# Regrouping the expert choice from tiles 5-7 and 8-10 to 5-8 and 9-10, and reordering the handover from attention to experts

## What was changed

The third group of the choice becomes tiles 5 to 8 and the fourth 9 and 10. On VectorE the index of the first five tiles (rows_ahead) and the first copy of gate and up weights (copy_gu(0, 0)) move ahead of the scaling of tile 10, and locate(2) moves ahead of hidden(0). On GpSimd scatter(5) goes ahead of load(3), and scatter(7) ahead of load(4). On ScalarE rows_of(0, 0) and logits_out(8) move ahead of exponent(2), and the scalings of tiles 6, 7 and 8 move up. On TensorE turn(0, 0) moves ahead of route_rows(8), turn_kept(9) behind the first gate, and rank(2) ahead of the first up product.

```diff
--- before.py
+++ after.py
@@ -55,7 +55,7 @@
 NV = 3
 LAST = 10
 GROUPS = ((0, 3), (3, 6), (6, NT))
-CHOICES = ((0, 4), (4, 5), (5, 8), (8, NT))
+CHOICES = ((0, 4), (4, 5), (5, 9), (9, NT))
 AHEAD = CHOICES[1][1]
 NA = -(-(2 * AHEAD * W - E * (SLOT - 1)) // (2 * SLOT))
 CAP = B * Q
@@ -836,15 +836,15 @@
                     residual(9)
                     stat2(9)
                     aggr2(9)
+                    rows_ahead()
+                    weights_in(dve)
+                    dve.wait_ge(p1d, of(NT - 1))
+                    copy_gu(0, 0)
                     scale(10)
                     eps2(9)
-                    rows_ahead()
                     norm2(9)
                     residual(10)
                     second_norm(10)
-                    weights_in(dve)
-                    dve.wait_ge(p1d, of(NT - 1))
-                    copy_gu(0, 0)
                     shifted(2)
                     norm2(10)
                     softmax(2)
@@ -852,8 +852,8 @@
                     targets(0, 0)
                     targets(1, 1)
                     copy_gu(1, 1)
+                    locate(2)
                     hidden(0)
-                    locate(2)
                     shifted(3)
                     copy_gu(2, 0)
                     targets(2, 0)
@@ -1148,12 +1148,13 @@
                     add_norm(9)
                     add_norm(10)
                     load(2, 0)
+                    scatter(5)
                     load(3, 1)
-                    scatter(5)
                     scatter(6)
+                    scatter(7)
                     load(4, 0)
                     put(0, 0)
-                    for t in range(7, NT):
+                    for t in range(8, NT):
                         scatter(t)
                     put(1, 1)
                     load(5, 1)
@@ -1394,31 +1395,31 @@
                     rescale(9)
                     logits_out(7)
                     rows_turned(8)
+                    rows_of(0, 0)
+                    logits_out(8)
                     exponent(2)
-                    logits_out(8)
                     rescale(10)
-                    rows_of(0, 0)
                     rows_turned(9)
                     weights_in(act)
                     silu(0, 0)
                     logits_out(9)
                     weighed(5)
+                    weighed(6)
                     rows_turned(10)
                     rows_of(1, 1)
                     copy_dn(0, 0)
-                    weighed(6)
                     silu(1, 1)
                     logits_out(10)
                     hid_turned(0)
+                    weighed(7)
                     exponent(3)
-                    weighed(7)
                     rows_of(2, 0)
                     copy_dn(1, 1)
                     silu(2, 0)
                     hid_turned(1)
+                    weighed(8)
                     copy_dn(2, 0)
                     rows_of(3, 1)
-                    weighed(8)
                     silu(3, 1)
                     weighed(9)
                     hid_turned(2)
@@ -1820,17 +1821,17 @@
                     project_out(10)
                     route_rows(7)
                     turn_kept(8)
+                    turn(0, 0)
                     route_rows(8)
-                    turn(0, 0)
-                    turn_kept(9)
                     pe.wait_ge(routed, 1)
                     weights_in(pe)
                     e = expert(0)
                     gate(0, 0, e)
+                    turn_kept(9)
+                    pe.wait_ge(oed, of(10))
+                    rank(2)
                     route_rows(9)
                     up(0, 0, e)
-                    pe.wait_ge(oed, of(10))
-                    rank(2)
                     turn_kept(10)
                     turn(1, 1)
                     e_last, e = e, expert(1)
```

## The computation

```python
def _L0_ffn_ref(x, ln_gamma, ln_beta, router_w, gate_up_w, down_w):
    xn = _layernorm(x, ln_gamma, ln_beta)
    xf = xn.reshape(-1, D)
    logits = jnp.clip(xf @ router_w.T, -CLAMP, CLAMP)
    e = jnp.exp(logits - jnp.max(logits, axis=-1, keepdims=True))
    probs = e / (jnp.sum(e, axis=-1, keepdims=True) + ROUTER_EPS)
    probs = jnp.clip(probs, ROUTER_EPS, 1.0)
    topk_p, topk_i = jax.lax.top_k(probs, TOP_K)          # TOP_K = 2 of 8
    dense_gate = jnp.zeros((N, N_EXPERTS)).at[jnp.arange(N)[:, None], topk_i].add(topk_p)
    for eid in range(N_EXPERTS):
        xe = xf * dense_gate[:, eid:eid + 1]
        gate, up = jnp.split(xe @ gate_up_w[eid].T, 2, axis=-1)   # 512 each
        out = out + (silu(gate) * up) @ down_w[eid].T
    return x + out

h = h + _L0_attn_ref(_layernorm(h), ...)
h = h + _L0_ffn_ref(_layernorm(h), ...)
h = h + _L1_attn_ref(_layernorm(h), ...)
h = h + _L1_ffn_ref(_layernorm(h), ...)
```

## The kernel as it stood

| what | before |
|---|---|
| median of 3 runs (lowest to highest) | 518.35 us (516.05 to 520.7) |
| profiled execution, its time | 519.23 us |
| profiled execution, its span | 517.4 us |
| TensorE busy, share of the span | 460.2 us, 89% |
| VectorE, ScalarE, GpSimd busy | 56%, 43%, 47% |
| first gate matmul of the experts starts | 164.44 us |
| second gate starts | 174.61 us |
| TensorE done with the fifth tile of expert rows (idle 5.73 us after it) | 202.1 us |
| VectorE, index of the first five tiles (rows_ahead, L715 to L725) | 154.20 to 156.36 us |
| GpSimd, first scatter of tile 5; last scatter of tile 10 starts | 175.55 us; 198.52 us |

### Its profile

How to read it: one execution, slowest core, us unless ns; L and a number is a source line. 1 busy time by engine, 2 the same in 40 slices (tenths; PEclk the granted TensorE clock), 3 DMA queues, 4 the chain that set the end, 5 groups by cost and what they waited for, 6 DMA issues and landing times.

```text
span 517.4 us, 11068 instructions
## 1 busy us (share of the span) xinstructions
PE 460.2 (89%) x3828; PEld 270.2 (52%) x3829; DVE 291.4 (56%) x906; ACT 223.6 (43%) x501; POOL 241.2 (47%) x356
## 2 busy tenths in 40 slices
PE   5899999998966996899999999179999999899997
PEld 4566666665653442344444444045667665466564
DVE  1345677768777476133333332246787778474753
ACT  0344545456531762233333333045655664435331
POOL 3021234444886576333333332373544348139894
PEclk9999999989865798799999999779999999899999
DMA  8755599950122122111111110320300000000000
GB/s 310 292 218 194 196 287 293 260 225 2 38 54 102 36 72 59 47 43 41 41 41 41 41 42 20 119 62 20 136 2 3 3 2 1 1 12 20 23 19 24
DMA packets 19956, 44.51 MB, mean 86 GB/s; under 512 B 4781, under 2 KB 8419, under 8 KB 18756
## 3 DMA queue, kind: packets, MB, share of 16 engines
q1 hardware_dynamic: 13924, 35.54, 21.1%
q0 software_dynamic: 5984, 8.34, 5.6%
HBM read 27.48 MB, written 16.42 MB: 85 GB/s over the span
## 4 chain that ended last, share of the span: by engine, by line
PE 73%; issue 7%; DVE 7%; POOL 5%; DMA 4%; ACT 3%; SPq 0%; POOLq 0%; DVEq 0%; ACTq 0%
PE psum L1742 14%; PE psum L1561 10%; PE psum L1885 7%; PE psum L1781 7%; PE psum L1540 6%; PE psum L1609 5%; PE psum L1648 4%; PE psum L1934 3%; POOL expert_inputs L1086 3%; PE psum L1620 3%; PE psum L1669 3%; PE psum L1767 2%; PE psum L1586 2%; DMA expert_inputs<-work,chosen_sb 2%; PE psum L1732 1%
## 5 line engine op out<-in xcount | busy, mean ns | idle before, releaser
L1742 PE MATMUL psum<-w_gu,work 128*64 x176 | 89.8, 635 | 3.3 <-ACT work L1335 2.3
L1742 PE MATMUL psum<-work 128*64 128x512 f32 x176 | 89.8, 635 | 0.0
L1561 PE MATMUL psum<-wqkv_sb,work 128*111 128x256 f32 (+1 forms) x176 | 70.0, 525 | 1.2 <-issue 0.6
L1034 POOL TENSOR_TENSOR work<-work 111x512 f32<-111x512 f32 x22 | 28.9, 1316 | 62.3 <-DVE work L529 39.1
L1113 POOL DMA_INDIRECT expert_outputs<-work,dst_u x22 | 27.3, 1240 | 63.5 <-DVE work L787 57.4
L1028 POOL TENSOR_TENSOR rstd<-veps,halfneg 111x2 f32<-111x2 f32 x22 | 16.5, 748 | 71.0 <-DVE veps L582 67.8
L1885 PE MATMUL psum<-w_gu 128*111 128x512 f32 x88 | 42.8, 609 | 1.4 <-ACT w_gu L1461 1.4
L1341 ACT ACTIVATE work<-psum 128x512 f32<-128x512 f32 x22 | 13.1, 596 | 70.1 <-PE psum L1767 70.0
L1781 PE MATMUL psum<-w_dn,work 128*64 x176 | 42.6, 385 | 0.8 <-ACT work L1341 0.8
L1742 PEld LDWEIGHTS psum<-w_gu,work 128*64 128x64 f32 x176 | 22.6, 143 | 39.2 <-issue 37.1
L1781 PE MATMUL psum<-work 128*64 128x256 f32 x176 | 42.6, 385 | 0.0
(11 more groups left out here) (190 smaller groups left out, 998.3 us busy)
## 6 DMA issues: line engine op xcount, KB each, us to landing
expert_inputs<-work SPq DMA_DIRECT2D x1, 9509.0 KB, 42.9
w_gu<-gate_up SPq DMA_DIRECT2D x9, 1024.0 KB, 5.8
w_dn<-down SPq DMA_DIRECT2D x9, 512.0 KB, 7.3
w_gu<-patches SPq DMA_DIRECT2D x11, 333.0 KB, 3.0
work<-expert_outputs SPq DMA_DIRECT2D x10, 224.0 KB, 2.8
wqkv_sb<-wqkv SPq DMA_DIRECT2D x2, 768.0 KB, 6.2
out<-w_gu SPq DMA_DIRECT2D x10, 111.0 KB
w_gu<-tok_w SPq DMA_DIRECT2D x2, 384.0 KB, 4.3
```

The costliest lines, as they stand in the source:

```text
L1034: P.tensor_tensor(cosd[s], cosd[s], sind[s], ALU.add).then_inc(rad, 1)
L1561: mm = T.matmul(b_[0:W, 0:w_], xnT[s][:, c * W:(c + 1) * W], wqkv_sb[:, c, o:o + w_], start=c == 0, stop=c == 1)
L1742: mm = T.matmul(b_[r0:r0 + SLOT, :], exT[s][:, c * ROWS + r0:c * ROWS + r0 + SLOT], w_, start=c == 0, stop=c == 1)
```

## On the chip

Run time went up by 0.79%.

| what | before | after |
|---|---|---|
| median, all timed executions | 518.91 us (20) | 522.63 us (20) |
| lowest to highest | 516.05 to 524.53 us | 520.24 to 526.88 us |
| ratio to before, 95% interval | | 1.0079 (1.0061 to 1.0098) |
| median of the executions' mean granted TensorE clock | 0.940 (31 later ones) | 0.938 |
| profiled execution: time, span | 519.23, 517.4 us | 525.02, 523.2 us |

The account below looks back on a forecast made before the run. Bound by the sixth expert tile's load, waiting until tiles 5 to 10 are scattered. +1.3 us, less 0.3 at scatter 9 and some for the clock, made about +0.5: 518.8 us, between 514.3 and 522.3; within 1%: 0.83.

Parts of the forecast that it names:

- a sum of +0.5 us: Whole kernel: +1.3 us, less 0.3 us at scatter 9 and some for a clock rising earlier, about +0.5 us.
- the size of the stall: VectorE ahead of tile 10's scaling: index 2.16 us and first weight copy against 2.29 idle, scaling slips about 2.1 us.
- the second gate 1.3 us later: TensorE, second gate of the experts: starts some 1.3 us later, after TensorE waits for the third choice's ranking.
- 0.3 us less waiting ahead of tile 9's scatter: GpSimd: scatter 9 waits 0.3 us less, taken off the +1.3 us.
- something won by a clock that rises earlier: TensorE: an unsized gain from a clock that rises earlier, taken off the sum.
- The first gate didn't come sooner: TensorE: first gate could start about 1.5 us sooner, its load no longer sharing DMA engines with the next layer's weights.
- The wait for the ranks: TensorE ahead of the first up product: waits 1 to 2 us for the third choice's ranking; choice ends 168.7, not 167.4.
- its rival: Second gate and up: ranking wait keeps the clock low, 4.8 us more, 523.1 us; slower in all given 0.08.
- scattering tiles 5 to 8 sooner would win nothing: GpSimd: these scatters start about 3 us earlier, but tile 9's still needs ScalarE's TensorE-paced scaling; last scatter and load stay.
- The 3.68 us of the gate behind that load: TensorE, sixth tile: eight gate matmuls at half clock take 3.68 us instead of 1.94; forecast to stay.

## Looking back

### Why the prediction was wrong

The forecast was 518.8 us, between 514.3 and 522.3, from a sum of +0.5 us; the change took 522.63 us, 0.8% more than before.

**The main cause.** The first copy of weights was put ahead of the scaling of the last attention tile on VectorE, and in the new order of the other engines its delay reached the end. With that copy alone put back, the changed kernel took 0.9955 of the time before (0.9916 to 0.9994) instead of 1.0079; by the medians of all executions it took 517.39 us, beside 518.80 for the kernel before. The traces show the way. Positions here are counted from VectorE's copy of the second choice's counts, the last step up to which the programs are the same. With the weight copy in front the scaling started at 11.30 us, with the copy behind at 9.12. TensorE, which can't turn and project that tile before, stood for 4.32 us instead of 2.16. Its projection and residual release the router of the tiles, and behind that stand the turning of the first expert tile and the first gate: 19.58 us with the copy in front, 17.41 with it behind. The third choice ended at 24.34 instead of 22.32, the second gate began at 31.37 instead of 26.48, and the sixth expert tile was turned at 66.24 instead of 59.84. Part of this is the clock: the median of the executions' mean granted clocks was 0.938 with the copy in front and 0.947 with it behind. Executions of the kernel before took 516.2 us at 0.947 (mean of six) and 521.1 at 0.931 (mean of eleven), so an estimate from these gives 2.8 us of the 5.2 us between the two medians to the clock and the rest to the later start.

**The step that failed: the size of the stall.** The prediction had the last tile's scaling slip by 2.1 us, the index (2.16 us) fitting into a gap of 2.29 and the copy (2.26 us with the wait ahead of it) filling the rest. The scaling slipped by 3.9 us. The copy took what was forecast, 1.04 us of waiting and 1.23 of work. The index took 4.07 us, not 2.16. It had moved from a place where GpSimd mostly stood idle to one where it was busy: one cast took 0.82 us instead of 0.17, a TENSOR_SCALAR on 128x8 0.70 instead of 0.15, and the step after it 0.65 instead of 0.17, while GpSimd issued a scatter and ran two additions. Not every step there was slowed: one on 128x5 that ran while the scatter was issued took 0.23 us, as before. That it was GpSimd's work is borne out by the profile of the changed kernel with the ranks alone put back, where the additions ended before the last two steps of the index: these took 0.15 and 0.17 us, and the whole index 3.39. The Trainium skill, GPSIMD Engine Reference, section 1, Specifications, states that GpSimd's interfaces to SBUF are shared with VectorE, with contention for VectorE's instructions in a 2-port perf mode or with two SBUF inputs; the 0.82 us beside the 0.17 fit that, but no trace shows which of the two conditions a step met.

**What the sum made of it.** The sum was the second gate 1.3 us later, 0.3 us less waiting ahead of tile 9's scatter, and something won by a clock that rises earlier: +0.5 us. In the profiles the second gate came 2.0 us later. It ran at half clock, where before it ran at the full one, so the up product behind it came 3.7 us later (35.99 us against 32.25), the last scatter 3.5 us later and the sixth tile's turning 3.6 us later. No gain by the clock was seen.

**The first gate didn't come sooner.** The prediction gave it 1.5 us, since the first load no longer meets the next layer's weights. That part happened: before, the weights were issued at 156.86 us and the load at 157.10, and the DMA engines were 82 to 84% busy from 158 to 162; after, the load went out at 161.10 and the weights at 163.21, with the engines 8% busy from 161 to 163. From the load's issue to the turning of its rows it was 4.3 us instead of 5.1. But the load itself went out 1.5 us later, behind an inverse square root on GpSimd that waited 3.44 us for VectorE, and TensorE turned the rows behind the router, which was 3.9 us late. The first gate came 0.34 us later.

**The wait for the ranks was there, and was not the cause by itself.** The third choice ended 2.2 us later, where 1.3 were forecast. TensorE waited 0.66 us for it, where 1 to 2 were forecast. With the ranks alone put back behind the first up product the kernel still took 1.0067 of the time before.

**The clock.** The prediction named as its rival that the wait for the ranks keeps the clock low through the second gate and the up product behind it, for 523.1 us. In the profile of the changed kernel the clock was granted in full only at about 182.8 us, 15.5 us after the first gate's start, and the second gate's matmuls took 1.06 us instead of 0.59; the up product behind it ran at full clock. Over all executions the median clock fell from 0.940 to 0.938 only, by the estimate above 0.6 us, so this rival is a part of the loss and not its main part. That its 523.1 us lies near the measured 522.63 is chance, as the loss stayed when the wait that it rests on was gone (1.0067). That the number of matmuls at the lower clock varies from run to run of one kernel is stated in the Trainium skill, TensorE: Matmul & The Clock Gate, Part 1, What's actually happening; the executions of the kernel before, with mean granted clocks between 0.925 and 0.950, agree.

**What held.** The prediction said that scattering tiles 5 to 8 sooner would win nothing, because tile 9's scatter needs a scaling on ScalarE that is paced by TensorE. It had them about 3 us sooner; tiles 5 to 7 came 1.0 to 2.3 us sooner and tile 8 0.6 us later. But the reason was right: in the changed kernel GpSimd waited 3.17 us for the scaling of tile 9. With that scaling and tile 10's moved up by one place, and the weight copy still in front, the time went from 1.0079 to 1.0002 of before (0.9967 to 1.0038), with the load of the sixth tile at 56.6 us instead of 62.8. So, as far as this one run shows, the copy's delay reaches the time by way of this scaling. (In its profile the index took 3.39 us, and the last attention tile's scaling came at 10.07 us, not at 11.30.) The 3.68 us of the gate behind that load, at half clock, stayed as well.

**What stays open.** In the kernel before, index and copy in front of the scaling cost nothing that could be told (0.9989), and neither did the index alone (1.0014). So the copy in front costs only together with something in the rest of the change. It isn't the ranks alone. The grouping couldn't be separated: with the old groups the kernel took 1.0055, but TensorE then waited 1.57 us for the fourth choice and GpSimd 5.53 us for tile 8's scaling, which the new arrangement doesn't have. ScalarE's scaling of tile 9 stands behind the fourth tile's silu in the old order too, so its place alone doesn't explain the difference. Which part of the new order makes the copy's delay count wasn't settled.

### What to carry to other kernels

A gap on one engine is not free room for whatever fits its length: the 2.29 us before the scaling were followed by work that TensorE waited for, and the index that was to fill them took nearly twice its time beside a busy GpSimd. Put a step in the place where its own consumer comes last: the copy that only the first gate needs cost that gate 0.27 us when it ran just ahead of it, and cost the scaling 2.2 us when it ran early. Bring a step forward only as far as the next engine of the chain follows; here GpSimd's head start on tiles 5 to 7 ended in 3.17 us of waiting for ScalarE.

### What the runs showed of the hardware that was not expected

- Some of VectorE's smallest instructions, of 5 to 8 elements a partition, took 0.65 to 0.82 us beside work on GpSimd where they took 0.15 to 0.17 with GpSimd idle; others beside it weren't slowed (0.23 us before and after).
- In the profile of the changed kernel TensorE was busy for 1.5 to 2.0 us of each 2 us from 168 us on, except one stretch of 1.44, and the granted clock still stayed at half until 182.8. In the profile of the changed kernel with the weight copy alone put back it rose at about 168, 4 us after the first gate began.
- In the changed kernel with the ranks alone put back, TensorE waited 1.11 us in the stretch of 182 to 184 us and was busy throughout the two stretches behind it; the granted clock was 1.00, 0.76 and 0.50 in the three.
